# Earlier statistics, normalised rows on GpSimd and 40 unread matrix products in a transformer block with cross-attention

### Which function is being tuned?

```python
def _L0_xattn_ref(modality1, modality2, ln1_g, ln1_b, ln2_g, ln2_b, Wq, bq, Wk, bk, Wv, bv, Wo, bo):
    x1 = layernorm(modality1, ln1_g, ln1_b)
    x2 = layernorm(modality2, ln2_g, ln2_b)
    q = x1 @ Wq + bq
    k = x2 @ Wk + bk
    v = x2 @ Wv + bv
    scores = jnp.einsum('bqe,bke->bqk', q, k) * scaling
    attn = jax.nn.softmax(scores, axis=-1)
    ctx = jnp.einsum('bqk,bke->bqe', attn, v)
    return ctx @ Wo + bo
...
def _layer(x, wqkv, qs, ksc, wo, lg, lb, w1, b1, w2, b2):
    h = shift_token(x)
    q, k, v = jnp.split(h @ wqkv, 3, axis=-1)
    ...
    q = l2norm(q) * qs
    k = l2norm(k) * ksc
    q, k = rotary_xpos(q, k)
    o = local_attention(q, k, v)
    ...
    x = x + o @ wo
    h = shift_token(x)
    h = (h - mu) / jnp.sqrt(var + 1e-05) * lg + lb
    h = h @ w1 + b1
    a, g = jnp.split(h, 2, axis=-1)
    h = a * jax.nn.gelu(g, approximate=False)
    return x + h @ w2 + b2
...
x = x + jnp.tanh(g_xattn[0]) * _L0_xattn_ref(_layernorm(x), ctx_768, ...)
x = x + jnp.tanh(g_ffn[0]) * _L0_ffn_ref(_layernorm(x), ...)
```

### What does the change do?

The means and inverse deviations of all four groups get places of their own, so that their computation waits for no earlier group, and the statistics of group 3 are taken a step earlier. The normalised token rows of groups 1 to 3 and the scaled `w1g` are computed on GpSimd in two or one wide passes, the first group's rows stay on VectorE. The context rows are normalised in place. The copy of the values out of PSUM passes from VectorE to ScalarE. The 24 products for the biases and what waits for them move from step -6 to step -2, and to another bank. At six places TensorE does products of a constant tile with itself into a bank that nothing reads: 12 before the first load is awaited, 6 after the constants, 10 after the scores and 3 after the transposed probabilities of group 0, 4 after the context transposes and 5 after the values of group 1.

```diff
-        mv, cmv = sb("mv", [128, GB, 2]), sb("cmv", [128, GB, 2])
-        lnxc, rxc = sb("lnxc", [128, 2 * GB]), sb("rxc", [128, 2 * GB])
-        mr = sb("mr", [128, GB])
+        mv, cmv = sb("mv", [128, NG, GB, 2]), sb("cmv", [128, NG, GB, 2])
...
-        zx, zc = cut(N, GB, D), cut(NC, GB, DC)
+        zx = [cut(N, GB, D) for _ in range(2)]
...
+            def wide(t, parts, n):
+                return t.unsqueeze(2).to_broadcast([parts, GB, n])
+
             def context_in(g):
 
-                r = rxc[0:NC, GB:2 * GB]
+                c = ct[:, g * GB:(g + 1) * GB, :]
+                pool.wait_ge(x_mc, GB * g + GB)
+                T(c, c, wide(cmv[0:NC, g, :, 0], NC, DC), ALU.subtract).then_inc(x_cc, 1)
+                pool.wait_ge(x_cc, g + 1)
                 pool.wait_ge(x_rs, g + 1)
-                if g > 0:
-                    pool.wait_ge(x_cT, g)
-                T(mr[0:NC, :], cmv[0:NC, :, 0], r, ALU.mult).then_inc(x_mr, 1)
-                T(zc[:], ct[:, g * GB:(g + 1) * GB, :], r.unsqueeze(2).to_broadcast([NC, GB, DC]), ALU.mult).then_inc(x_mr, 1)
-                pool.wait_ge(x_mr, 2 * g + 2)
-                T(zc[:], zc[:], mr[0:NC, :].unsqueeze(2).to_broadcast([NC, GB, DC]), ALU.subtract).then_inc(x_zc, 1)
+                T(c, c, wide(rxc[0:NC, g, GB:2 * GB], NC, DC), ALU.mult).then_inc(x_zc, 1)
+
+            def normed(g):
+
+                z = zx[g % 2]
+                pool.wait_ge(x_mx, GB * g + GB)
+                if g > 1:
+                    pool.wait_ge(x_xT, g - 1)
+                T(z[:], xt[:, g * GB:(g + 1) * GB, :], wide(mv[:, g, :, 0], N, D), ALU.subtract).then_inc(x_cx, 1)
+                pool.wait_ge(x_cx, g)
+                pool.wait_ge(x_rs, g + 1)
+                T(z[:], z[:], wide(rxc[:, g, 0:GB], N, D), ALU.mult).then_inc(x_zx, GB)
+
+            def scaled_w1():
+                pool.wait_ge(ld_w1, 16)
+                pool.wait_ge(ld_small, 16)
+                for l in range(DEPTH):
+                    T(w1g[:, l, :], w1_raw[:, l, :], lgb[:, 0, l:l + 1].to_broadcast([D, 2 * HID]), ALU.mult).then_inc(layer_w1, 1)
...
-                if (g := x_at(n, 11)) is not None:
-                    context_in(g)
+                if n == -11:
+                    context_in(0)
+                    context_in(1)
+                    normed(1)
+                if n == -9:
+                    bias_gated()
                 if (g := x_at(n, 8)) is not None:
                     add_bias(g)
+                if n == -8:
+                    context_in(2)
+                    normed(2)
+                    context_in(3)
+                    normed(3)
+                    scaled_w1()
                 if (G := group_at(n, 7)) is not None:
...
-            pipeline(step, -11, ITEMS + 4, before={-9: bias_gated})
+            pipeline(step, -11, ITEMS + 4)
...
+            def unread(k):
+
+                for _ in range(k):
+                    mm(ps[:, KB, 0:128], ones[:], ones[:], start=True, stop=True)
+
+            pe.wait_ge(cst_v, 1)
+            unread(12)
...
+            unread(6)
...
-                    last = tr(ps[:, own(g), i * N:(i + 1) * N], zx[:, i, :], idn)
...
-                    last = tr(ps[0:DC, FB, i * NC:(i + 1) * NC], zc[:, i, :], idn[0:NC, 0:NC])
+                    last = tr(ps[0:DC, FB, i * NC:(i + 1) * NC], ct[:, g * GB + i, :], idn[0:NC, 0:NC])
                 last.then_inc(x_cT, 1)
+                if g == 1:
+                    unread(4)
...
+                if g == 1:
+                    unread(5)
...
+                if g == 0:
+                    unread(10)
...
+                if g == 0:
+                    unread(3)
...
             def bias_products():
-                pe.wait_ge(ld_w, 16 * 3)
+                pe.wait_ge(ld_w1, 16)
                 pe.wait_ge(ld_small, 16)
-                pe.wait_ge(set_out, 4)
-                pe.wait_ge(bob_sum, 1)
+                pe.wait_ge(x_res, 2 * GB)
                 for l in range(DEPTH):
                     for s in range(2):
                         for c, (o, m) in enumerate(CH):
                             k = l * 6 + s * 3 + c
-                            last = mm(ps[0:m, SA, k:k + 1], w1_raw[:, l, s * HID + o:s * HID + o + m], lgb[:, 1, l:l + 1],
+                            last = mm(ps[0:m, OB, k:k + 1], w1_raw[:, l, s * HID + o:s * HID + o + m], lgb[:, 1, l:l + 1],
                                       start=True, stop=True)
                 last.then_inc(b1_ps, 1)
+
+            def constants_out():
+                pe.wait_ge(set_out, 4)
+                pe.wait_ge(bob_sum, 1)
+                pe.wait_ge(ld_wqkv[0], 16)
+
+            def last_weights():
+                bias_products()
+                pe.wait_ge(ld_wo, 16)
+                pe.wait_ge(ld_w2, 16)
...
-                else:
-                    pe.wait_ge(b1_done, 3)
...
-                    pe.wait_ge(x_res, 2 * GB)
+                    pe.wait_ge(b1_done, 3)
...
+                if n == -2:
+                    last_weights()
...
-            pipeline(step, -13, ITEMS + 6, before={-6: bias_products, -5: lambda: pe.wait_ge(ld_wqkv[0], 16), B - 5: lambda: pe.wait_ge(ld_wqkv[1], 16)})
+            pipeline(step, -13, ITEMS + 6, before={-5: constants_out, B - 5: lambda: pe.wait_ge(ld_wqkv[1], 16)})
...
             A = nc.scalar.activation
             act.dma_start(pk_[:], pack).then_inc(ld_pack, 16)
             act.dma_start(sm[:], small).then_inc(ld_small, 16)
-            act.dma_start(w1_raw[:], w1).then_inc(ld_w, 16)
-            act.dma_start(wo_raw[:], wo).then_inc(ld_w, 16)
-            act.dma_start(w2_raw[:], w2).then_inc(ld_w, 16)
+            act.dma_start(w1_raw[:], w1).then_inc(ld_w1, 16)
+            act.dma_start(wo_raw[:], wo).then_inc(ld_wo, 16)
+            act.dma_start(w2_raw[:], w2).then_inc(ld_w2, 16)
...
-                A(lnxc[:, 0:GB], mv[:, :, 1], ACT.Ln, bias=eps2t[:], scale=1.0 + EPS).then_inc(x_ln, 1)
-                A(lnxc[0:NC, GB:2 * GB], cmv[0:NC, :, 1], ACT.Ln, bias=epst[0:NC, :]).then_inc(x_ln, 1)
+                A(lnxc[:, g, 0:GB], mv[:, g, :, 1], ACT.Ln, bias=eps2t[:], scale=1.0 + EPS).then_inc(x_ln, 1)
+                A(lnxc[0:NC, g, GB:2 * GB], cmv[0:NC, g, :, 1], ACT.Ln, bias=epst[0:NC, :]).then_inc(x_ln, 1)
                 act.wait_ge(x_ln, 2 * g + 2)
-                if g > 0:
-                    act.wait_ge(x_zx, GB * g)
-                    act.wait_ge(x_zc, g)
-                A(rxc[:], lnxc[:], ACT.Exp, scale=-0.5).then_inc(x_rs, 1)
+                A(rxc[:, g, :], lnxc[:, g, :], ACT.Exp, scale=-0.5).then_inc(x_rs, 1)
...
+            def values_out(g):
+                act.wait_ge(x_v_ps, g + 1)
+                if g > 0:
+                    act.wait_ge(x_y_ps, g)
+                A(xv[:].rearrange("p b d -> p (b d)"), ps[0:NC, FB, :], ACT.Copy).then_inc(x_v, 1)
+
...
+                if g > 0:
+                    act.wait_ge(x_z2, GB * g)
...
-                if (g := x_at(n, 15)) is not None:
+                if (g := {-15: 0, -11: 1, -9: 2, -6: 3}.get(n)) is not None:
...
+                if (g := x_at(n, 11)) is not None:
+                    values_out(g)
...
-                if g > 0:
-                    dve.wait_ge(x_rs, g)
-                for i in range(GB):
-                    V.bn_aggr(mv[:, i, :], bst[:, i, :]).then_inc(x_mx, 1)
+                for i in range(GB):
+                    V.bn_aggr(mv[:, g, i, :], bst[:, i, :]).then_inc(x_mx, 1)
...
-                if g > 0:
-                    dve.wait_ge(x_zc, g)
-                for i in range(GB):
-                    V.bn_aggr(cmv[0:NC, i, :], cst[0:NC, i, :]).then_inc(x_mc, 1)
+                for i in range(GB):
+                    V.bn_aggr(cmv[0:NC, g, i, :], cst[0:NC, i, :]).then_inc(x_mc, 1)
...
-                dve.wait_ge(ld_w, 16 * 3)
-                dve.wait_ge(ld_small, 16)
-                for l in range(DEPTH):
-                    V.tensor_scalar(w1g[:, l, :], w1_raw[:, l, :], lgb[:, 0, l:l + 1], None, ALU.mult).then_inc(layer_w1, 1)
                 dve.wait_ge(b1_ps, 1)
                 for c, (o, m) in enumerate(CH):
-                    V.tensor_tensor(b1_all[0:m, :, c::3], ps[0:m, SA, 0:12].rearrange("p (l s c) -> p l s c", l=2, s=2)[:, :, :, c],
+                    V.tensor_tensor(b1_all[0:m, :, c::3], ps[0:m, OB, 0:12].rearrange("p (l s c) -> p l s c", l=2, s=2)[:, :, :, c],
...
-            def normed(g):
-                dve.wait_ge(x_rs, g + 1)
-                if g > 0:
-                    dve.wait_ge(x_xT, g)
-                for i in range(GB):
-                    V.tensor_scalar(zx[:, i, :], row(xt, g * GB + i), mv[:, i, 0:1], rxc[:, i:i + 1],
+            def first_normed():
+                dve.wait_ge(x_rs, 1)
+                for i in range(GB):
+                    V.tensor_scalar(zx[0][:, i, :], row(xt, i), mv[:, 0, i, 0:1], rxc[:, 0, i:i + 1],
                                     ALU.subtract, ALU.mult).then_inc(x_zx, 1)
-
-            def values_out(g):
```

(31 more changed lines are left out.)

### Where does the old version spend its time?

The page is one execution under the profiler, slowest core; times in us unless marked ns, Lnnn a source line. Parts: engine busy times, 40 slices in busy tenths (PEclk is TensorE's granted clock), DMA queues, the critical chain, the costliest instruction groups (busy, mean ns, idle before and its releaser), DMA issues.

```text
span 402.3 us, 8852 instructions
## 1 busy us (share of the span) xinstructions
PE 357.2 (89%) x2890; PEld 226.2 (56%) x2890; DVE 317.3 (79%) x1148; ACT 306.4 (76%) x943; POOL 211.2 (53%) x228
## 2 busy tenths in 40 slices
PE   1669667898999799999999999999999999999784
PEld 1548334565666446665666566556665665566331
DVE  3661899999999969995999599969987998764313
ACT  3232548787989787997899789988988898887432
POOL 2511164765875535792679267826774675534010
PEclk9955789899999999999999999999999999999968
DMA  7900000000000000000000000000000000000000
GB/s 243 321 1 2 1 0 1 2 2 3 2 0 2 2 0 2 2 1 2 2 2 1 2 2 2 1 3 2 0 2 2 2 0 29 2 2 26 2 26 27
DMA packets 2546, 7.29 MB, mean 18 GB/s; under 512 B 413, under 2 KB 653, under 8 KB 2501
## 3 DMA queue, kind: packets, MB, share of 16 engines
q1 hardware_dynamic: 1701, 4.41, 3.2%
q10 hardware_dynamic: 720, 1.99, 1.5%
q0 software_dynamic: 80, 0.33, 0.2%
HBM read 5.68 MB, written 1.05 MB: 17 GB/s over the span
## 4 chain that ended last, share of the span: by engine, by line
PE 62%; DVE 12%; issue 9%; ACT 2%; POOLq 0%; POOL 0%; DVEq 0%; ACTq 0%
PE ps L377 17%; PE ps L541 8%; PE ps L573 7%; PE ps L600 7%; PE ps L607 5%; PE ps L524 5%; PE ps L525 5%; PE ps L534 4%; DVE shared L984 2%; DVE pp L1015 2%; DVE sn L999 2%; PE ps L617 1%; DVE cs L996 1%; PE ps L621 1%; ACT pp L779 1%
## 5 line engine op out<-in xcount | busy, mean ns | idle before, releaser
L377 PE MATMUL ps<-wqkv_raw,xs 128*128 128x512 f32 x192 | 102.4, 635 | 5.1 <-DVE sn L999 5.0
L779 ACT ACTIVATE pp<-pp,nm 128x128 f32<-128x128 f32 x256 | 98.9, 393 | 0.0
L321 POOL TENSOR_TENSOR cs<-cs,sn 128x512 f32<-128x512 f32 x64 | 81.4, 1275 | 7.1 <-DVE sn L999 6.8
L1015 DVE CUSTOM_DVE_ANT_0 pp<-ps,tb,rr 128x128 f32<-128x128 f32 x256 | 74.3, 347 | 0.3 <-issue 0.3
L314 POOL TENSOR_TENSOR pp<-pp,pri 128x512 f32<-128x512 f32 x64 | 65.8, 1040 | 11.8 <-DVE pri L1022 11.8
L333 POOL TENSOR_SCALAR ssc<-ss 128x16 f32<-128x16 f32 x32 | 7.8, 243 | 114.3 <-DVE ss L1007 114.3
L792 ACT ACTIVATE rT<-ps 128x512 f32<-128x512 f32 x64 | 34.7, 594 | 19.8 <-PE ps L541 19.8
L779 ACT ACTIVATION_READ_ACCUMULATOR pp<-pp,nm 128x1 f32 x256 | 49.3, 193 | 0.0
L377 PEld LDWEIGHTS ps<-wqkv_raw,xs 128*128 128x128 f32 x192 | 31.7, 193 | 30.5 <-issue 23.1
L996 DVE TENSOR_TENSOR cs<-ps,ctab 128x512 f32<-128x512 f32 x64 | 43.9, 687 | 4.4 <-ACT sqr L703 3.9
L573 PEld LDWEIGHTS ps<-rT 64*128 64x128 f32 x512 | 31.1, 187 | 22.3 <-issue 22.3
(11 more groups left out here) (121 smaller groups left out, 589.8 us busy)
## 6 DMA issues: line engine op xcount, KB each, us to landing
wqkv_raw<-in_wqkv_dram SPq DMA_DIRECT2D x2, 768.0 KB, 15.5
out_dram<-shared SPq DMA_DIRECT2D x4, 256.0 KB, 2.3
w_raw<-in_w_dram ACTq DMA_DIRECT2D x1, 682.0 KB, 9.0
xt<-in_x_dram SPq DMA_DIRECT2D x2, 256.0 KB, 6.8
wo_raw<-in_wo_dram ACTq DMA_DIRECT2D x1, 512.0 KB, 11.1
xt<-in_x_dram SPq DMA_DIRECT2D x1, 512.0 KB, 12.3
w_raw<-in_w_dram ACTq DMA_DIRECT2D x1, 384.0 KB, 14.6
ct<-in_ctx_dram SPq DMA_DIRECT2D x2, 180.0 KB, 8.0
```

What stands on the lines that cost most here:

```text
L321: T(cs[m.j][:, part], cs[m.j][:, part], sn[m.j][:, part], ALU.add).then_inc((aq_done, ak_done)[s], 1)
L377: mm(ps[:, bank, :], xs[:, m.b, 0:N], wqkv_raw[:, m.layer, part * INNER:(part + 1) * INNER], start=True, stop=True).then_inc((q_ps, k_ps, ...
L779: A(pp[m.j][:, a, c, :], pp[m.j][:, a, c, :], ACT.Exp, bias=nm[m.j][:, a * 4 + c:a * 4 + c + 1], scale=-1.0, accum_out=psum_[m.j][:, a * 4 ...
L1015: last = V.tensor_tensor_reduce(out=pp[m.j][:, a, c, :], in0=ps[:, SA + a, c * 128:(c + 1) * 128], in1=msk[:], scale=rr[m.j][:, h:h + 1], ...
```

### What were the times without the change?

| | |
|---|---|
| time, median of 3 runs | 407.79 us (402.03 to 412.64) |
| the profiled execution: its time, its span | 404.1 us, 402.3 us |
| mean granted clock of TensorE | 0.951 |
| TensorE matmul (PE) busy | 357.2 us, 89% |
| VectorE (DVE) busy | 317.3 us, 79% |
| ScalarE (ACT) busy | 306.4 us, 76% |
| GpSimd (POOL) busy | 211.2 us, 53% |

### What was expected?

The prediction took a serial chain to about 50 us, then VectorE, as the bound where the change acts. Its terms, 4.6 + 4 + 4.3 - 1 = 11.9 us, about 12, gave 396 us, range 389 to 403.

### Did it help?

The kernel now needs 3.4% less time.

The changed kernel takes 391.22 us (median of 4 runs, 390.68 to 391.52), the kernel before 406.62 us in the same comparison (median of 4, 402.03 to 412.64). The ratio is 0.9656, with a 95% interval of 0.9569 to 0.9743: faster by 3.4%. The medians count every run; the ratios here leave out the slowest runs of a kernel, which is why they differ by some tenths of a per cent. The profiled execution took 391.35 us, with a span of 389.6 us against 402.3.

The account below looks back on a forecast made before the run.

Parts of the forecast that it names:

- the likeliest case: Whole kernel: 396 us, range 389 to 403; chance of faster by over 2% 0.66, of within 2% 0.31.
- Its two terms for the chain: Serial chain up to about 50 us: 4.6 us for moved bias products and 4 us for the clock.
- its term for the stretch behind: From 50 to 97 us, VectorE busy nearly throughout: 4.3 us of work leaves it, less 1 us.
- The bias products leave the chain: Ahead of group 1's scores: the 24 bias products move to where TensorE has slack, 4.6 us off the chain.
- its term for the clock: 22 to 44 us: TensorE's 13 us of work without bias products halves at full clock, 6.5 us less, counted as 4.
- The clock kept up by unread products: 22 to 44 us, clock 0.50: 40 unread products keep it up; 6.5 us possible, 4 counted.
- The fear behind the discount: After group 1's scores: the wait without unread products may lower the clock again; with delayed real products, 4 us counted, not 6.5.
- VectorE's relief, from 50 to 97 us: Group 3's normalised rows (2.9 us) and two value copies (1.4) leave VectorE: 4.3 us, less 1 for GpSimd.
- GpSimd's longer queue: GpSimd's rotations: a longer queue delays them, part of the case that ends within 2%, at 402 us.
- The prediction's way to the other side: Clock falls despite unread products, GpSimd's queue delays rotations, little more than moved bias products remains: 402 us, within 2%.
- The two engines slow each other: Rows took 789 ns each on VectorE where GpSimd ran beside them; GpSimd gets more work, so 1 us off.
- A head start reaches the end whole: 100 to 300 us: TensorE busy 97% at clock 1.00, order of work unchanged, so a head start should arrive whole.

### Why was the prediction right in its sum, and where its terms were not?

The kernel before took 406.6 to 407.8 us, and the changed kernel 391.2 us, ratio 0.9656 (0.9569 to 0.9743). The main cause is that the chain of work ahead of self-attention ends earlier: in the traces self-attention's first turn (VectorE's product with the turned queries of item 0, for their rotation) begins at 35.4 us and not at 46.5, 11.0 us earlier; the lead is 12.4 us at VectorE's fourth copy of the values of self-attention, which came at 98.8 us before and at 86.3 after, and 12.6 at the last one. Three parts of the change bring it, and none is the whole. They are the 40 unread products, the bias products moved out of the chain, and the early rows (the statistics taken earlier, the rows and `w1g` on GpSimd, the copy of the values on ScalarE). Added alone to the kernel before, the unread products gave 402.5 us, the moved bias products 402.5, the early rows 404.0. The changed kernel without the unread products took 397.3 us, with the bias products back in their place 394.8, and without the early rows 397.9. The intervals of the ratios are some 0.5 to 0.9% wide to either side, so by the times the parts can't be ranked.

*The time: 396 us, 389 to 403, faster.* It was 391.2, inside the range and 5 us under the likeliest case. The forecast gain was 12 us; the two profiled executions differ by 12.7, the medians by 15.4, and by 14.2 without the longest run of the kernel before (412.6 us). The difference between these lies in the kernel before, whose runs spread: with 13 runs it had 401.8 to 412.8 us, and the longer runs had on the whole the lower mean granted clock (404.1 us at 0.960, 412.8 at 0.933). The four runs of the changed kernel lie within 0.9 us, at 0.971 to 0.977. The prediction took the sum from one trace of a kernel whose clock varies from run to run and had no term for it. That the forecast 11.9 us lies so near the lead of 12.4 us in the trace is partly luck. Its two terms for the chain made 8.6 us, and the chain gave 11.0; its term for the stretch behind made 3.3, and that stretch gave 1.4.

*The bias products leave the chain: 4.6 us.* Moved alone, they gave 4.5 us by the medians and 3.1 by the ratio (0.992); the trace has 5.8 us at the first turn and 3.0 left at the fourth value copy. The price of 4.6 us holds at half clock only. With the clock kept up they take 2.45 us where they stood, and putting them back into the changed kernel delayed the first turn by 2.3 us. The sum did not count them twice, since its term for the clock left them out. But gains measured singly don't add: at the first turn the moved products alone led by 5.8 us, the unread products alone by 6.0, the two together by 9.5.

*The clock kept up by unread products: 4 us, where 6.5 were to be had.* Taking them out of the changed kernel cost 4.2 us at the first turn of the trace (35.4 against 39.6 us without the unread products), and 6.0 us by the medians. The granted clock from 22 to 44 us was 0.50 before, 0.97 after, and 0.77 without the unread products. The fear behind the discount was that the wait after the scores of group 1, where no unread product stands, would lower the clock. It did in the kernel with unread and moved products but without the early rows: 2.19 us of idle time, and the first projection took 1.92 us. It did not in the changed kernel, where GpSimd had the rows of group 2 ready before that wait: 0.50 us of idle time, and 1.02 us for the same projection. The same pair stands without the unread products: the clock fell behind that wait with the moved products alone (2.19 us idle, 1.92 us), and stayed up with the early rows beside them (0.50 us idle, 1.02 us). Idle time is not the whole of it. With the bias products back in their place there was none at that wait, and the clock had fallen all the same: 1.00 while they ran, 0.57 in the 4 us behind them. The Trainium skill, "TensorE: Matmul & The Clock Gate", in "HAM oscillation — how this bites in real kernels", says that waits between bursts of matmuls can put TensorE back to half rate each time, so that the same transition is paid again and again. The traces agree: in the kernel with the unread products alone, a stop of 3.54 us after 50 us was followed by score products of 2.08 us, against 1.16 in the kernel after.

*VectorE's relief, from 50 to 97 us: 4.3 us of rows and copies that leave it, less 1, so 3.3 us.* This is the step that failed, in place more than in size. The early rows were looked for in the stretch where VectorE is busy throughout, and of their worth only a part is there: against the kernel that lacks nothing but the early rows, the stretch from the first to the fourth value copy was 1.5 us shorter (27.8 us against 29.4). Another 1.5 us came in the chain before it, where the rows of group 2 used to be made after the maximum of group 1, and the transposes waited for them; the prediction had no such term. In all, the trace of the kernel without this part was 3.1 us behind at the fourth value copy. Its time was 6.6 us longer (397.9 against 391.2), but 2.2 us of the 6.3 between the two profiled executions lie behind the last value copy, where its clock stayed low for longer, so the time overstates what the early rows bring. The 4.3 us that TensorE waited from 20 to 100 us for VectorE's copy of the values are gone too, with the copy on ScalarE; no run moved the copy and left the rows, so how the relief divides between them is open. Further, the parts need each other: added to the kernel before, the unread products led by 6.0 us at the first turn and kept 2.7 of it to the fourth value copy; added to the early rows, they raised the lead there from 5.2 to 10.9 us.

*GpSimd's longer queue.* The prediction's way to the other side, 402 us, had the clock fall in spite of the unread products and GpSimd's queue delay its rotations. The clock stayed at 1.00 from 22 to 38 us. The delay by GpSimd is there, of the bias addition and of the first rotation, and small. The timeline after shows GpSimd's two passes for `w1g` ahead of the addition of the bias to group 1 (L327) and of its part of the first rotation (L339), and VectorE's residual (L1011) waiting for the bias:

```profile
35.32 2.60 POOL L315 TENSOR_TENSOR w1g<-w_raw,sm 128x682 f32<-128x682 f32 x2
...
37.88 1.26 POOL L327 TENSOR_TENSOR xt<-xt,bob 128x512 f32<-128x512 f32 x1
39.23 1.12 DVE L1011 SCALAR_TENSOR_TENSOR xt<-ps,xrt,xt 128x128 f32<-128x128 f32 x4 [1.44 <-POOL xt L327]
39.33 1.26 POOL L339 TENSOR_TENSOR cs<-cs,sn 128x512 f32<-128x512 f32 x1
```

GpSimd's part of the rotation starts 3.9 us after VectorE's product begins, where it was 2.5 before. TensorE then stands idle for 3.51 us, against 2.16 before, and its clock is 0.54 from 43.0 to 46.6 us (in the kernel before it fell at this place too: 0.50 from 51.9 to 53.6). The lead falls from 11.0 to 9.3 us at the keys of item 0. By the first value copy it is 12.3, so the loss didn't last. A kernel with `w1g` behind that addition was not run; what it would bring is open.

*The two engines slow each other: 1 us off.* The last four rows of the second normalisation ahead of 100 us take 792 ns each after as before, and no run here isolates what GpSimd's extra work cost VectorE. The Trainium skill, "SBUF — State Buffer", in "Who interferes with whom", says that VectorE's `tensor_scalar` can take a port pair that it shares with GpSimd, and that the one holding it blocks the other for the whole instruction. The trace agrees in that the same 128x128 instruction took between 334 and 1305 ns: four of them at 28.1 us, with no GpSimd instruction beside them, took 1.12 us in all, and four at 81.4 us, beside GpSimd's products, 2.93.

*A head start reaches the end whole.* So it did: 12.4 us at the fourth value copy, 12.6 at the last value copy at 353 us, and 12.7 between the spans.

### What carries over to other kernels?

Where one engine (here TensorE) is the slowest of the steady stage and a serial chain stands before it, time taken off the chain arrives at the end in full, but only if the stage in between can follow: the unread products alone won 6.0 us and kept 2.7. Say for which order of the steps a price holds, since two remedies for a chain at half clock overlap: the bias products are worth 4.6 us of TensorE's time at half clock and 2.45 at full. And before putting unread products into a wait, see whether its producer can move to an idle engine: the wait that GpSimd's early rows shortened, from 2.19 to 0.50 us, was one behind which the clock otherwise fell again. Last, before taking a difference of a few us between two times as the worth of a part, see in the traces where it arises: 2 us of it came three times from the clock in the last 39 us, in a stretch that no part had changed.

### What did the runs show of the hardware that was not expected?

The spread of a kernel's runs went, on the whole, with TensorE's granted clock: 13 runs of the kernel before went from 401.8 us at 0.959 to 412.8 at 0.933. The kernel with the bias products put back had a fall of the clock near 125 us in its profiled run, after a stretch with TensorE half busy (2.07 of 4 us), and took 2.2 us more from there. The changed kernel was about as idle at the same place, and its clock stayed at 1.00. Its two windows:

```profile
120.00:124.00 4.00, 2.18 (x22) 1.39 (x20) 3.96 (x6) 2.85 (x11) 2.19 (x2) 1.00 0.00 0
124.00:128.00 4.00, 2.94 (x37) 2.14 (x36) 3.94 (x21) 2.34 (x7) 1.86 (x3) 1.00 0.00 0
```

Two kernels with nearly the same load there can so part by 2.2 us; what decides it was not tested. The same holds for the end of the kernel, where equal work took 36.8 to 37.3 us in five profiled executions and 38.8 to 39.0 in three, the clock staying near 0.5 for longer.

A TensorE without idle time did not keep its clock either. The 24 bias products began at full clock in all seven kernels other than the one before. In each of them the clock was down right behind or already during them, mostly with no wait between. In the changed kernel, while they ran and in the 4.4 us behind:

```profile
53.10:55.60 2.50, 2.47 (x26) 2.41 (x25) 2.47 (x9) 2.47 (x14) 0.06 (x1) 1.00 0.01 3
55.60:60.00 4.40, 4.40 (x20) 2.41 (x22) 2.64 (x5) 2.90 (x14) 3.47 (x3) 0.61 0.00 2
```

The clock was 1.00 and then 0.61. With them back in their place it was 1.00 and then 0.57. Behind the ten unread products of 18.1 to 20.6 us it stayed at 1.00, in spite of 0.75 us of idle time. So moving the bias products took not only their own time out of the chain but also a fall of the clock; what it costs where they now stand was not measured.
